# Second-pass gate and value products in three rounded-part products, with both splits on GpSimd and gelu's table loaded early

## The chip, the cores and the metric

One core of a Trainium2 chip runs the whole program. The metric is the device time of one execution in microseconds (us); three runs of the kernel before are shown, and one more execution was recorded by the hardware profiler.

## What is computed

The input x is 4 sequences of 2048 rows with 256 channels, all in float32. Four residual layers follow one another; the weights of the two feed-forward layers are the same. The third layer is the one that the change touches:

```
x = x + attention(layernorm(x))          # 16 heads, causal
x = x + ffn(layernorm(x))                # 256 -> 1024, butterfly, gelu, butterfly, -> 256
x = x + mixing(layernorm(x))             # below
x = x + ffn(layernorm(x))

mixing: new_state = x_t + state * d;  prev_t = state before row t
        v_in = x * time_mix_v + prev * (1 - time_mix_v)
        r_in = x * time_mix_r + prev * (1 - time_mix_r)
        out  = sigmoid(r_in @ Wr.T) * ((v_in @ Wv.T) @ Wo.T)
```

The key product of that layer is not used by its output.

## The kernel before

The program has four phases in a row on one core: a phase that folds the butterfly stages into one 256x1024 and one 1024x256 matrix and multiplies Wv and Wo into one 256x256 matrix (`w_vo`), the projections, the attention, and `block_passes`, in which the change lies. `block_passes` goes over 16 blocks of 512 rows twice. The first pass adds attention's output product and the first feed-forward layer, the second pass adds the mixing layer and the second feed-forward layer. The results of the first pass stay in SBUF (`x_all`).

Each of the five engines runs its own `body(first, b, j)` for the blocks in order; no scheduler moves anything. Within a body the front of the next block (`after`) is interleaved with the feed-forward part of the present one. TensorE's body is the list that matters: `turns_a` (transposes of the next block's normalised rows), `up` (8 hidden tiles, 6 matmuls each), `gate_product` and `layer_product` of the next block, three quarters of `down`, `turns_b`, and the last quarter of `down`.

In the second pass the next block's two products get their inputs from VectorE. `decay_sum` has four steps, put before the first four low halves of the hidden tiles (`low_half_of_hidden`): the scan over time, the difference, then `r_in` (in the buffer `num`), then `v_in` (in the buffer `inv_rows`); each of the last two signals `mixed`. TensorE waits for `mixed` alone and multiplies float32 operands: `rows_product` is 4 row groups by 2 channel halves, each recorded as two matmuls in the profile, so 16 a product. `gate_product` writes PSUM tile `d_w`, `layer_product` writes `d_turn`.

All other large products are made differently: an operand is rounded to a high part in the type fp32r, the rest is rounded to a low part, and three matmuls are made of the parts (`HALVES`: high x high, high x low, low x high). The first pass does this in its own branch of `layer_product`, with `a_t`, `a_low` and `wo_half`, 24 matmuls.

GpSimd's body takes the inverse standard deviations of two layer norms (`inverse_std`, a small add and a small power) and adds a bias row (`x_bias`, 4 instructions); in the first pass also `normalise` (one 128x1024 product) and `add_bias`. Its instructions run strictly in this order. ScalarE's body copies the transposed rows (`copy_a`), makes gelu and the rounded copy of each hidden tile (`gelus`), then the next block's sigmoid (`gate_of`) and the copies of its second transposes (`copy_b`). Sigmoid and gelu lie in different tables, so ScalarE loads a table ahead of each in every block of the second pass. A wait is on a semaphore's count, and the lines that wait or are waited for here are these:

```
wait(pe, gelu_done, HT * t + m - 1)            # up, before hidden tile m
wait(pe, mixed, 2 * t + 1)                     # gate_product;  2 * t + 2 in layer_product
wait(pe, h_low, HT * (t + 1))                  # down
wait(dve, w_ready, along(False, b, j))         # decay_sum, before r_in and v_in are written
```

Of the kernel before, what the change touches and what calls it, by code (L numbers as in the profile page):

```python
# [12 lines left out]
P = 128  # L13
# [1209 lines left out]
def block_passes(nc, k, w):  # L1223
# [4 lines left out]
    with ExitStack() as ctx:  # L1228
# [11 lines left out]
        x_bias = sb("x_bias", [P, 2, TT, D])  # L1240
        xn = sb("xn", [P, TT, D])
        gelu = sb("gelu", [P, RAW, BLK])
        wo_half, x_t, stats, mean_var, rstd = k.wo_half, k.x_t, k.stats, k.mean_var, k.rstd

        mix_t = num[:, 0]
        r_in = num[:, 1]
        v_in = inv
        mix_rows = sb("mix_rows", [P, TT, D])
        diff = sb("diff", [P, CT, BLK])
        state = sb("state", [P, CT, 1 + BLK])  # L1250
# [37 lines left out]
        summed = sem("summed")  # L1288
        diffed = sem("diffed")
        mixed = sem("mixed")  # L1290
        stored = [sem(f"stored{i}") for i in range(2)]
        block = ctx.enter_context(nc.Block())
        tiles = "b (n j p) c -> (b n) p j c"
# [72 lines left out]
        @block.gpsimd  # L1366
        def _(pool):
            inverse_std = lambda i, t: k.inverse_std(pool, i, t)

            def body(first, b, j):  # L1370
                t = along(first, b, j)
                z = j % 2
                after = following(first, b, j)
                if after and after[0]:
                    k.normalise(pool, t + 1)
                    k.add_bias(pool, t + 1)
                elif after:
                    inverse_std(0, after[1] * BPS + after[2])
                if t:
                    inverse_std(1, t)  # L1380
                wait(pool, x_ready, t - 1)
                wait(pool, xn_done[1], t + 1)
                for a in range(TT):
                    ins = pool.tensor_tensor(x_bias[:, z, a], x_mid[z][:, a], k.row_bias[:, 1], ALU.add)
                ins.then_inc(bias_done, 1)
            sequences(pool, body)

        @block.vector
        def _(dve):
# [46 lines left out]
            def last_inverse():  # L1436

                z = (GROUPS - 1) % 2
                wait(dve, k.sums_spread[z], 16 * (GROUPS // 2) * UNITS)
                wait(dve, k.inv_stored[z], 16 * ((GROUPS // 2) * UNITS - 1))  # L1440
                dve.reciprocal(k.inv_sums[:, z], k.sums[:, z]).then_inc(k.inv_ready, 1)

            def low_half_of_context(b, j):
                t = b * BPS + j
# [69 lines left out]
            def body(first, b, j):  # L1514
                after = following(first, b, j)
                later = after and following(*after)
                for m in range(HT):
                    if after and not after[0] and m < 4:
                        decay_sum(*after[1:], m)
                    low_half_of_hidden(first, b, j, m)  # L1520
                    if along(first, b, j) == 0 and m == 1:
                        last_inverse()
                    if after and after[0] and m == 2:
                        low_half_of_context(*after[1:])
                    if later and not later[0] and m == 4:
                        statistics_front(*later[1:])
                if later and not later[0]:
                    norm_front(*later[1:])
                if after:
                    front(*after)  # L1530
                    low_half_of_turned(*after)
                back(first, b, j)
            sequences(dve, body)

        @block.scalar
        def _(act):
            def copy_a(first, b, j):
                t = along(first, b, j)
                if first:
                    wait(act, scaled, t + 1)  # L1540
                    wait(act, w_ready, t)
                    act.activation(a_t[:], num[:, j % 2], ACT.Copy).then_inc(copied_a, 1)  # L1542
                else:
                    wait(act, turn_a, b * BPS + j + 1)
                    wait(act, diffed, CT * (b * BPS + j))
                    for c in range(CT):
                        ins = act.activation(mix_t[:, c], p_wide[:, c], ACT.Copy)  # L1547
                    ins.then_inc(copied_a, 1)

            def copy_b(first, b, j):  # L1550
                t = along(first, b, j)
                wait(act, turn_b, t + 1)
                wait(act, h_ready, HT * t)
                for c in range(CT):
                    act.activation(x_t[0][:, c], p_turn[:, c], ACT.Copy).then_inc(copied_b, 1)  # L1555

            def gate_of(first, b, j):
                if not first:
                    t = b * BPS + j
                    wait(act, r_ready, t + 1)  # L1560
                    wait(act, mixed, 2 * t + 2)
                    wait(act, w_read, along(first, b, j))
                    for a in range(2):
                        ins = act.activation(gate[:, 2 * a:2 * a + 2], p_w[:, 2 * a:2 * a + 2], ACT.Sigmoid)
                    ins.then_inc(gate_done, 1)

            def gelus(first, b, j, lo, hi):

                t = along(first, b, j)
                for m in range(lo, hi + (hi == HT)):  # L1570
                    if m < HT:
                        wait(act, h_ready, HT * t + m + 1)
                        wait(act, h_low, HT * t + m + 1 - RAW)
                        act.activation(gelu[:, m % RAW], p_h[:, m % 2], ACT.Gelu,  # L1574
                                       bias=k.hidden_bias[:, m:m + 1]).then_inc(gelu_done, 1)
                    if m > 0:
                        wait(act, gelu_done, HT * t + m)
                        act.activation(hidden[0][:, m - 1], gelu[:, (m - 1) % RAW], ACT.Copy).then_inc(h_high, 1)  # L1578

            def body(first, b, j):  # L1580
                after = following(first, b, j)
                if after:
                    copy_a(*after)
                gelus(first, b, j, 0, HT)
                if after:
                    gate_of(*after)
                    copy_b(*after)
            sequences(act, body)

        @block.tensor  # L1590
        def _(pe):
# [19 lines left out]
                ins.then_inc(turn_b, 1)  # L1611

            def rows_product(out, left, right):

                for a in range(TT):
                    for c in range(CT):
                        ins = pe.matmul(out[:, a], left[:, c, a * P:(a + 1) * P], right[:, c],  # L1617
                                        start=(c == 0), stop=(c == CT - 1))
                return ins

            def gate_product(first, b, j):
                if not first:
                    t = b * BPS + j
                    wait(pe, copied_a, along(first, b, j) + 1)
                    wait(pe, mixed, 2 * t + 1)
                    rows_product(p_w, r_in, k.w_r).then_inc(r_ready, 1)

            def layer_product(first, b, j):
                t = along(first, b, j)
                if first:  # L1630
                    wait(pe, low_a, t + 1)
                    wait(pe, w_read, t)
                    for a in range(TT):
                        for c in range(CT):
                            for l, r in HALVES:
                                ins = pe.matmul(p_w[:, a], (a_t, a_low)[l][:, c, a * P:(a + 1) * P],  # L1636
                                                wo_half[r][:, c], start=(c == 0 and l + r == 0),
                                                stop=(c == CT - 1 and l == 1))
                    ins.then_inc(w_ready, 1)
# [51 lines left out]

def memory_map(nc):
    m = Map()
    m.values = nc.sbuf_base
# [12 lines left out]
def shared_tensors(nc, k, w):  # L1707


    k.v_all = Shelf(nc, k.map.values, k.map.operands)("v_all", [P, UNITS, KB, GH * HD])  # L1710
    k.x_all = Shelf(nc, k.map.values, k.map.operands)("x_all", [P, NBLK, TT, D])
    even = Shelf(nc, k.map.operands, k.map.late)
# [176 lines left out]
def hybrid_block(nc, w):  # L1889
# [7 lines left out]
    with ExitStack() as ctx:  # L1897
# [7 lines left out]
        k.w_r = sb("w_r", [P, CT, D])  # L1905
        k.w_vo = sb("w_vo", [P, CT, D])
        k.setup_done = sem("setup_done")
        k.map = memory_map(nc)
        shared_tensors(nc, k, w)
# [36 lines left out]
```

## Time and profile before

| what | value |
|---|---|
| median of 3 runs | 2705.36 us (2701.89 to 2706.33) |
| profiled execution, own time | 2702.72 us |
| its span | 2701.0 us |
| TensorE busy | 2546.6 us, 94% |
| VectorE busy | 2103.1 us, 78% |
| ScalarE busy | 1697.6 us, 63% |
| GpSimd busy | 565.5 us, 21% |
| granted TensorE clock, mean | 0.98 |
| first pass | about 1764 to 2160 us |
| second pass | about 2160 to 2701 us |

The span is the recorded execution from its first to its last instruction; its own time adds 1.7 us around that. A share of busy time is a mean over stages with different limits. The second pass is the stage that the change touches, and it is read in the trace from the order of one block's instructions. A matmul's recorded end is modelled, so starts are compared with starts.

### The profile page before, as it was taken

The page shows a single profiled execution, that of the slowest core. Times are in us where ns is not written, and L with a number is a line of the kernel's source. Part 1 is how long each engine was busy: PE and PEld are TensorE (multiplying, and loading weights), DVE is VectorE, ACT ScalarE, POOL GpSimd, SP SyncE. Part 2 cuts the span into 40 slices and gives each one's busy share as a digit, 9 for nine tenths or more (in the row PEclk, how much of TensorE's full clock was granted, in tenths as well). Part 3 has the DMA queues.
Part 4 walks back from the last instruction along what each step waited for, and adds up shares of the span by engine and source line. Part 5 has one row for each costly group of instructions (what it writes and reads, how often), then busy time and mean ns, then how long its engine had stood idle before and what let it go on. Part 6 is the DMA issues. An engine that isn't in the chain of part 4 may idle for free. (4 is left out here: it accounts for less than half of the span.)

```text
span 2701.0 us, 49599 instructions
## 1 busy us (share of the span) xinstructions
PE 2546.6 (94%) x18484; PEld 1594.5 (59%) x18484; DVE 2103.1 (78%) x3093; ACT 1697.6 (63%) x3159; POOL 565.5 (21%) x1208
## 2 busy tenths in 40 slices
PE   3998899999999999999999999899999999999999
PEld 2875334443344334333433343379999998888888
DVE  7667999999999999999999999445454577777774
ACT  4442587777777777777777777744344445455444
POOL 0111121221121212121211122243423221112111
PEclk7997799999999999999999999999999999999999
DMA  6693330332133113312330330431111000000000
GB/s 133 243 305 142 56 57 15 65 61 42 30 61 65 34 38 61 65 21 51 61 61 16 60 61 14 138 98 54 42 43 36 17 1 24 17 17 17 16 16 24
DMA packets 116444, 160.39 MB, mean 59 GB/s; under 512 B 42155, under 2 KB 75694, under 8 KB 110062
## 3 DMA queue, kind: packets, MB, share of 16 engines
q1 hardware_dynamic: 102750, 152.73, 23.1%
q10 hardware_dynamic: 13456, 4.50, 0.8%
q8 instruction: 148, 2.42, 0.4%
q14 instruction: 90, 0.74, 0.1%
HBM read 94.14 MB, written 61.34 MB: 58 GB/s over the span
## 5 line engine op out<-in xcount | busy, mean ns | idle before, releaser
L1068 ACT ACTIVATE prob<-p_score 128x512 f32<-128x512 f32 x2176 | 1132.9, 606 | 372.5 <-PE p_score L1092 372.3
L965 DVE TENSOR_REDUCE part_max<-p_peak 128x2 f32<-128x1024 f32 x896 | 1060.8, 1216 | 80.0 <-PE p_peak L1125 73.8
L1092 PE MATMUL p_score<-q_op,k_op 50*128 50x512 f32 (+3 forms) x2560 | 868.2, 417 | 58.4 <-DVE part_max L965 16.6
L1125 PE MATMUL p_peak<-k_op,q_op 48*128 48x512 f32 (+3 forms) x2560 | 872.8, 436 | 13.1 <-DVE part_max L965 10.4
L1092 PEld LDWEIGHTS p_score<-q_op,k_op 50*128 50x128 f32 x2560 | 405.3, 186 | 582.9 <-DVE part_max L965 322.1
L1148 PE MATMUL p_out<-prob,v_op 128*32 128x512 f32 (+3 forms) x5120 | 587.8, 540 | 0.0
L1125 PEld LDWEIGHTS p_peak<-k_op,q_op 48*128 48x128 f32 x2560 | 401.9, 190 | 28.8 <-DVE part_max L965 24.1
L1666 PE MATMUL d_y<-down_half,d_hidden 128*128 128x256 f32 x3072 | 384.6, 285 | 4.8 <-DVE d_hidden L1460 4.7
L1666 PEld LDWEIGHTS d_y<-down_half,d_hidden 128*128 128x128 f32 x3072 | 373.2, 191 | 6.4 <-DVE d_hidden L1460 5.6
L1654 PE MATMUL d_h<-x_t,up_half 128*128 128x512 f32 x1536 | 362.4, 393 | 9.6 <-ACT d_gelu L1574 6.9
L1654 PEld LDWEIGHTS d_h<-x_t,up_half 128*128 128x128 f32 x1536 | 286.0, 189 | 75.0 <-ACT d_gelu L1574 13.7
L914 POOL TENSOR_SCALAR_AFFINE_SELECT prob<-prob 128x256 f32<-128x256 f32 (+1 forms) x448 | 194.5, 450 | 504.7 <-ACT prob L1068 504.7
L1460 DVE TENSOR_TENSOR d_hidden<-d_gelu,d_hidden 128x512 fp32r<-128x512 f32 x256 | 174.0, 701 | 120.4 <-ACT d_hidden L1578 120.4
L1555 ACT ACTIVATE x_t<-d_turn 128x512 fp32r<-128x512 f32 x62 | 33.7, 597 | 352.6 <-PE d_turn L1610 352.6
L1574 ACT ACTIVATE d_gelu<-d_h,hidden_bias 128x512 f32<-128x512 f32 x256 | 174.7, 689 | 81.3 <-PE d_h L1654 79.6
L1148 PEld LDWEIGHTS p_out<-prob,v_op 128*32 128x32 f32 x5120 | 107.4, 108 | 158.9 <-issue 81.6
L968 DVE TENSOR_REDUCE part_max<-p_peak 128x8 f32<-128x1024 f32 x128 | 153.4, 1219 | 28.6 <-PE p_peak L1125 28.2
L1578 ACT ACTIVATE d_hidden<-d_gelu 128x512 fp32r<-128x512 f32 x256 | 156.2, 623 | 0.0
L942 POOL TENSOR_SCALAR big<-neg_max 128x16 f32<-128x16 f32 x64 | 16.2, 254 | 667.4 <-DVE neg_max L1032 667.4
L1835 POOL TENSOR_SCALAR d_var_eps<-d_mean_var 128x4 f32<-128x4 f32 x48 | 15.3, 319 | 610.2 <-DVE d_mean_var L1397 605.9
L1116 PEld LDWEIGHTS p_peak<-above,pick 64*128 64x128 bf16 x1280 | 37.5, 95 | 152.6 <-DVE part_max L965 113.8
L1116 PE MATMUL p_peak<-above,pick 64*128 64x256 bf16 (+1 forms) x1280 | 114.8, 257 | 6.3 <-DVE part_max L965 2.9
(143 smaller groups left out, 2186.7 us busy)
## 6 DMA issues: line engine op xcount, KB each, us to landing
q_op<-q_parts SPq DMA_DIRECT2D x96, 256.0 KB, 7.8
k_op<-k_parts SPq DMA_DIRECT2D x96, 256.0 KB, 7.8
q_parts<-a_parts SPq DMA_DIRECT2D x32, 512.0 KB, 3.8
k_parts<-a_parts SPq DMA_DIRECT2D x32, 512.0 KB, 5.7
ctx<-o_t SPq DMA_DIRECT2D x64, 256.0 KB, 2.6
x_early<-in_L_attn_a_x SPq DMA_DIRECT2D x16, 512.0 KB, 6.3
num<-ctx SPq DMA_DIRECT2D x64, 128.0 KB
inv_rows<-inv SPq DMA_DIRECT2D x64, 128.0 KB
```

The lines of the kernel that those rows point to most:

```text
L914: ins = pool.affine_select(out=part, in_=part, compare_op=ALU.is_ge, fill=0.0, base=0, pattern=[[0, part.shape[1]], [1, P]], channel_multi ...
L965: dve.tensor_reduce(part_max[:, g, 2 * p:2 * p + 2, at], tile, AX.X, ALU.max)\
L968: dve.tensor_reduce(part_max[:, g, 2 * p:2 * p + 2, SLOTS - 1:SLOTS + 3], tile.rearrange("p b (x w) -> p b x w", w=P), AX.X, ALU.max)\
L1068: act.activation(prob[:, i % ST.PBUF, par, :], p_s[:, ST.place(z, s, par)], ACT.Exp, scale=SCALE)\
L1092: return pe.matmul(out[:, at:at + n], k_op[z][half(par, ROWS), p, kb * P:(kb + 1) * P], q_op[z][half(par, ROWS), p, q0:q0 + n], start=True ...
L1125: return pe.matmul(bank[:, at:at + n], q_op[y][half(par, PROD), p, q0:q0 + P], k_op[y][half(par, PROD), p, key:key + n], start=start, stop ...
L1148: return pe.matmul(p_o[32 * h:32 * h + 2 * HD, q0:q0 + n], v_op[y][:, kb, h, :], prob[:, slot, h % 2, at:at + n], start=start, stop=stop, ...
L1460: dve.tensor_tensor(hidden[1][:, m], gelu[:, m % RAW], hidden[0][:, m], ALU.subtract)\
L1574: act.activation(gelu[:, m % RAW], p_h[:, m % 2], ACT.Gelu, bias=k.hidden_bias[:, m:m + 1]).then_inc(gelu_done, 1)
L1578: act.activation(hidden[0][:, m - 1], gelu[:, (m - 1) % RAW], ACT.Copy).then_inc(h_high, 1)
L1654: ins = pe.matmul(p_h[:, m % 2], k.up_half[l][:, c, m * P:(m + 1) * P], x_t[r][:, c], start=(c == 0 and l + r == 0), stop=(c == CT - 1 and ...
L1666: ins = pe.matmul(p_y[:, a], hidden[l][:, m, a * P:(a + 1) * P], k.down_half[r][:, m], start=(m == 0 and l + r == 0), stop=(m == HT - 1 an ...
```

## The change

`rows_product` now takes both operands as pairs of parts and makes the three products of `HALVES`; the first pass, `gate_product` and `layer_product` all call it. GpSimd makes the parts of `r_in` and of `v_in`: a rounded copy of 128x1024 elements, then, after a wait for that copy, the subtraction of 128x1024 elements, which is written over `r_in` and `v_in` themselves. TensorE waits for the subtraction (`mixed_low`) where it waited for `mixed`. The parts of the two weight matrices are made once, in the last body of the first pass: the high parts by ScalarE into `wo_half`, the low parts by VectorE over the raw weights. The high parts of `r_in` and `v_in` lie in `a_t` and `a_low`, which the first pass no longer needs. ScalarE makes a gelu of one column into `spare` at the start of a body whose following block is in the second pass, ahead of `copy_a`. `w_r` and `w_vo` get other addresses, with no instruction for it.

```diff
+            def split_mixed(b, j, i):
+                n = 2 * (b * BPS + j) + i + 1
+                wait(pool, mixed, n)
+                wait(pool, w_ready, along(False, b, j))
+                apart(pool)
+                pool.tensor_copy(mix_high[i][:], (r_in, v_in[:])[i]).then_inc(mixed_high, 1)
+                wait(pool, mixed_high, n)
+                pool.tensor_tensor(mix_low[i][:], (r_in, v_in[:])[i], mix_high[i][:], ALU.subtract).then_inc(mixed_low, 1)
...
                 ins.then_inc(bias_done, 1)
+                if after and not after[0]:
+                    for i in range(2):
+                        split_mixed(*after[1:], i)
...
+            def low_half_of_squares():
+                for i, raw in enumerate((k.w_r, k.w_vo)):
+                    wait(dve, squares_high, i + 1)
+                    dve.tensor_tensor(k.square_low[i][:], raw[:], square_high[i][:], ALU.subtract)\
+                        .then_inc(squares_low, 1)
...
+            def gelu_table(first, b, j):
+                if not first:
+                    t = b * BPS + j
+                    act.activation(spare[:, t:t + 1], k.hidden_bias[:, 0:1], ACT.Gelu)
+
+            def high_half_of_squares():
+                wait(act, w_ready, NBLK)
+                for i, raw in enumerate((k.w_r, k.w_vo)):
+                    act.activation(square_high[i][:], raw[:], ACT.Copy).then_inc(squares_high, 1)
...
                 after = following(first, b, j)
+                if (first, b, j) == (True, *LAST):
+                    high_half_of_squares()
                 if after:
+                    gelu_table(*after)
                     copy_a(*after)
...
                 for a in range(TT):
                     for c in range(CT):
-                        ins = pe.matmul(out[:, a], left[:, c, a * P:(a + 1) * P], right[:, c],
-                                        start=(c == 0), stop=(c == CT - 1))
+                        for l, r in HALVES:
+                            ins = pe.matmul(out[:, a], left[l][:, c, a * P:(a + 1) * P], right[r][:, c],
+                                            start=(c == 0 and l + r == 0), stop=(c == CT - 1 and l == 1))
...
-                    wait(pe, mixed, 2 * t + 1)
-                    rows_product(p_w, r_in, k.w_r).then_inc(r_ready, 1)
+                    wait(pe, mixed_low, 2 * t + 1)
+                    if t == 0:
+                        wait(pe, squares_low, 2)
+                    rows_product(p_w, (mix_high[0], mix_low[0]), (square_high[0], k.square_low[0])).then_inc(r_ready, 1)
...
-                    wait(pe, mixed, 2 * (b * BPS + j) + 2)
-                    rows_product(p_mix, v_in, k.w_vo).then_inc(w_ready, 1)
+                    wait(pe, mixed_low, 2 * (b * BPS + j) + 2)
+                    rows_product(p_mix, (mix_high[1], mix_low[1]), (square_high[1], k.square_low[1]))\
+                        .then_inc(w_ready, 1)
```

The order of GpSimd's instructions around the end of a block of the second pass, before (`x_bias` belongs to the present block; the two pairs behind it are the inverse standard deviations of a later block's first norm and the next block's second norm):

```order
L1384 TENSOR_TENSOR d_x_bias<-d_x_mid,row_bias 128x256 [waits d_xn_done1,d_x_ready]
L1384 TENSOR_TENSOR d_x_bias<-d_x_mid,row_bias 128x256 x3
L1835 TENSOR_SCALAR d_var_eps<-d_mean_var 128x4 [waits d_stats_done0]
L1837 TENSOR_TENSOR d_rstd<-d_var_eps,minus_half 128x4 [waits d_eps_added0]
L1835 TENSOR_SCALAR d_var_eps<-d_mean_var 128x4 [waits d_stats_done1]
```

The same place in the changed program (`num` is `r_in`, `inv_rows` is `v_in`, `d_a_t` and `d_a_low` are their high parts):

```order
L1404 TENSOR_TENSOR d_x_bias<-d_x_mid,row_bias 128x256 [waits d_xn_done1,d_x_ready]
L1404 TENSOR_TENSOR d_x_bias<-d_x_mid,row_bias 128x256 x3
L1386 CAST d_a_t<-num 128x1024 [waits d_mixed,d_w_ready]
L1388 TENSOR_TENSOR d_mix_low_28225<-num,d_a_t 128x1024 [waits d_mixed_high]
L1386 CAST d_a_low<-inv_rows 128x1024 [waits d_mixed,d_w_ready]
L1388 TENSOR_TENSOR d_mix_low_28226<-inv_rows,d_a_low 128x1024 [waits d_mixed_high]
L1883 TENSOR_SCALAR d_var_eps<-d_mean_var 128x4 [waits d_stats_done0]
L1885 TENSOR_TENSOR d_rstd<-d_var_eps,minus_half 128x4 [waits d_eps_added0]
L1883 TENSOR_SCALAR d_var_eps<-d_mean_var 128x4 [waits d_stats_done1]
```

Four instructions of 128x1024 elements now stand between the bias and the inverse standard deviations.

ScalarE's instructions from one block's sigmoid to the next block's first gelus, before:

```order
L1564 ACT_TABLE_LOAD
L1564 ACTIVATE d_diff<-d_w 128x512 x2
L1555 ACTIVATE x_t_84<-d_turn 128x512 x2
L1547 ACTIVATE num<-d_w 128x512 x2
L1574 ACT_TABLE_LOAD
L1574 ACTIVATE d_gelu<-d_h,hidden_bias 128x512 x2
```

and in the changed program:

```order
L1595 ACT_TABLE_LOAD
L1595 ACTIVATE d_diff<-d_w 128x512 x2
L1586 ACTIVATE x_t_88<-d_turn 128x512 x2
L1602 ACT_TABLE_LOAD
L1602 ACTIVATE d_spare<-hidden_bias 128x1
L1578 ACTIVATE num<-d_w 128x512 x2
L1616 ACTIVATE d_gelu<-d_h,hidden_bias 128x512 x2
```

The load of gelu's table has moved from behind the copy into `num` (`copy_a`) to ahead of it, with the one-column gelu that calls for it.

## Rows read from the trace of the kernel before

**Rows 1.** Busy time by stretch, the second pass: us, engines, granted clock, DMA.

```profile
2160.00:2700.00 540.00, 528.95 (x3254) 476.89 (x3253) 370.20 (x770) 256.88 (x402) 95.25 (x130) 1.00 0.05 16
```

**Rows 2.** The chain that ended last, in order of time: start us, us, what.

```profile
1797.79 10.91 PE d_h L1654 x48
1811.55 8.67 PE d_y L1666 x72
...
2165.33 10.94 PE d_h L1654 x48
...
2390.32 8.46 PE d_h L1654 x36
2398.77 3.45 PE d_w L1617 x16
...
2405.68 8.63 PE d_y L1666 x72
```

**Rows 3.** Timeline of one later block of the second pass: start us, us, engine.

```profile
2386.89 3.02 PE L1654 MATMUL d_h<-x_t,up_half 128*128 128x512 f32 x12
2387.18 1.09 ACT L1547 ACTIVATE num<-d_w 128x512 f32<-128x512 f32 x2 [2.65 <-PE d_w L1600]
...
2388.28 1.28 ACT L1574 ACT_TABLE_LOAD   x1
...
2400.39 0.50 POOL L1835 TENSOR_SCALAR d_var_eps<-d_mean_var 128x4 f32<-128x4 f32 x1 [16.02 <-DVE d_mean_var L1397]
...
2400.98 1.32 POOL L1837 TENSOR_TENSOR d_rstd<-d_var_eps,minus_half 128x4 f32<-128x4 f32 x1
...
2405.72 1.29 DVE L1480 TENSOR_TENSOR d_diff<-d_turn,d_diff 128x512 f32<-128x512 f32 x2 [1.94 <-PE d_turn L1617]
...
2411.82 1.38 DVE L1404 TENSOR_SCALAR d_xn<-d_x_mid,d_mean_var,d_rstd 128x256 f32<-128x256 f32 x4 [1.60 <-issue]
```

**Rows 4.** Timeline of VectorE while the second pass's first block is prepared.

```profile
2166.52 0.06 DVE L1414 MEMSET d_state<- 128x2 f32 x1 [0.74 <-ACT num L1547]
...
2171.80 1.41 DVE L1432 SCALAR_TENSOR_TENSOR num<-d_diff,channel,d_state 128x512 f32<-128x512 f32 x2
...
2173.13 0.68 DVE L1460 TENSOR_TENSOR d_hidden<-d_gelu,d_hidden 128x512 fp32r<-128x512 f32 x1
2173.73 1.41 DVE L1432 SCALAR_TENSOR_TENSOR inv_rows<-d_diff,channel,d_state 128x512 f32<-128x512 f32 x2
```

**Rows 5.** Groups of GpSimd's instructions by line and shape: busy us, mean ns.

```profile
L1384 POOL TENSOR_TENSOR d_x_bias<-d_x_mid,row_bias 128x256 f32<-128x256 f32 x64 | 45.0, 734 | 25.9 <-DVE d_xn L1404 25.9
...
L1819 POOL TENSOR_TENSOR num<-num,inv_rows 128x1024 f32<-128x1024 f32 x16 | 38.5, 2404 | 24.9 <-DMA inv_rows<-inv 20.4 <-POOLq L764 3.3 <-issue 1.2
...
L905 POOL COPY v_op<-v_all 128x1024 f32<-128x1024 f32 x16 | 16.6, 1038 | 9.0 <-PE p_out L1148 9.0
```

**Rows 6.** Timeline, first pass, its first blocks: VectorE and GpSimd together, then TensorE.

```profile
1779.88 2.40 POOL L1819 TENSOR_TENSOR num<-num,inv_rows 128x1024 f32<-128x1024 f32 x1 [5.30 <-DMA inv_rows<-inv]
1780.12 2.72 DVE L1460 TENSOR_TENSOR d_hidden<-d_gelu,d_hidden 128x512 fp32r<-128x512 f32 x1 [0.67 <-ACT d_hidden L1578]
...
1783.38 1.17 POOL L1829 TENSOR_TENSOR x_all<-x_all,row_bias 128x256 f32<-128x256 f32 x1
1783.89 1.21 DVE L1460 TENSOR_TENSOR d_hidden<-d_gelu,d_hidden 128x512 fp32r<-128x512 f32 x1
...
1784.51 1.18 POOL L1829 TENSOR_TENSOR x_all<-x_all,row_bias 128x256 f32<-128x256 f32 x1
...
1785.16 3.02 PE L1666 MATMUL d_y<-down_half,d_hidden 128*128 128x256 f32 x23 [2.10 <-DVE d_hidden L1460]
```

**Rows 7.** TensorE as the first pass begins (timeline), then busy time by stretch.

```profile
1766.30 4.58 PE L1654 MATMUL d_h<-x_t,up_half 128*128 128x512 f32 x12 [2.65 <-PEq L764]
...
1767.00:1770.00 3.00, 3.00 (x9) 2.35 (x8) 0.00 (x0) 1.35 (x2) 3.00 (x4) 0.50 0.20 59
...
1783.00:1786.00 3.00, 0.90 (x8) 0.85 (x8) 3.00 (x4) 0.00 (x0) 3.00 (x4) 1.00 0.34 111
```

More of the change, by code:

```diff
@@ L1242, in block_passes @@
         gelu = sb("gelu", [P, RAW, BLK])
+        spare = sb("spare", [P, NBLK])
         wo_half, x_t, stats, mean_var, rstd = k.wo_half, k.x_t, k.stats, k.mean_var, k.rstd
@@ L1247, in block_passes @@
         v_in = inv
+        lows = Shelf(nc, k.map.late, k.map.attention_early)
+        lows("d_mix_space", [P, CT, BLK])
+        mix_high = [a_t, a_low]
+        mix_low = [lows(f"d_mix_low{i}", [P, CT, BLK], F32R) for i in range(2)]
+        square_high = wo_half
         mix_rows = sb("mix_rows", [P, TT, D])
@@ L1290, in block_passes @@
         mixed = sem("mixed")
+        mixed_high = sem("mixed_high")
+        mixed_low = sem("mixed_low")
+        squares_high = sem("squares_high")
+        squares_low = sem("squares_low")
         stored = [sem(f"stored{i}") for i in range(2)]
@@ L1516, in body @@
                 later = after and following(*after)
+                if (first, b, j) == (True, *LAST):
+                    low_half_of_squares()
                 for m in range(HT):
@@ L1581, in body @@
                 after = following(first, b, j)
+                if (first, b, j) == (True, *LAST):
+                    high_half_of_squares()
                 if after:
+                    gelu_table(*after)
                     copy_a(*after)
@@ L1632, in layer_product @@
                     wait(pe, w_read, t)
[L1633 to L1639, printed above, removed]
+                    rows_product(p_w, (a_t, a_low), wo_half).then_inc(w_ready, 1)
                 else:
                     wait(pe, low_b, CT * t)
-                    wait(pe, mixed, 2 * (b * BPS + j) + 2)
-                    rows_product(p_mix, v_in, k.w_vo).then_inc(w_ready, 1)
+                    wait(pe, mixed_low, 2 * (b * BPS + j) + 2)
+                    rows_product(p_mix, (mix_high[1], mix_low[1]), (square_high[1], k.square_low[1]))\
+                        .then_inc(w_ready, 1)
             def up(first, b, j):
@@ L1693, in memory_map @@
     m = Map()
-    m.values = nc.sbuf_base
+    m.squares = -(-nc.sbuf_base // 32) * 32
+    m.values = m.squares + 4 * 1024
     m.operands = m.values + 64 * 1024
@@ L1707, in shared_tensors @@
 def shared_tensors(nc, k, w):
+    squares = Shelf(nc, k.map.squares, k.map.values)
+    k.w_r = squares("w_r", [P, CT, D])
+    k.w_vo = squares("w_vo", [P, CT, D])
+    squares = Shelf(nc, k.map.squares, k.map.values)
+    k.square_low = [squares(f"square_low{i}", [P, CT, D], F32R) for i in range(2)]
     k.v_all = Shelf(nc, k.map.values, k.map.operands)("v_all", [P, UNITS, KB, GH * HD])
@@ L1904, in hybrid_block @@
         k.channel = sb("channel", [P, 5, CT])
-        k.w_r = sb("w_r", [P, CT, D])
-        k.w_vo = sb("w_vo", [P, CT, D])
         k.setup_done = sem("setup_done")
```

## The prediction

> **What bounds the kernel now.** The page's table of engines says TensorE 94%, but that is a mean over four phases, so I read the second pass by itself: TensorE is busy for 529 of 540 us there, at the full granted clock [rows 1]. The chain that ended last, next, runs through TensorE alone in this pass and shows one block as a list: `up` (d_h), the gate's product (d_w), the values' product (d_turn), `down` (d_y) [rows 2]. The reader is to see three things in it. The uninterrupted `up` is 48 matmuls in 10.91 to 10.94 us, as in the first pass and in the first block of the second; in the 15 later blocks it falls apart and its last 36 matmuls take 8.46. The two float32 products take 3.45 each. And the first pass makes its product of parts, 24 matmuls, between the end of `up` and the start of `down`: 1811.55 - 1797.79 - 10.91 = 2.85 us.
>
> The timeline of a later block says why `up` falls apart: ScalarE copies `num` until 2388.27, loads gelu's table for 1.28 us, and only then makes the first gelu, without which TensorE may not start the third hidden tile [rows 3]. From here on I count from the start of a block's `up` (2386.89). The gate's product begins at 2398.77 - 2386.89 = 11.88 and `down` at 2405.68 - 2386.89 = 18.79 [rows 2, 3].
>
> **The gains.** With no table in the way `up` ends at 10.94, not 11.88: 0.94 a block, in 15 blocks; the first block has no load there. ScalarE has been idle for 2.65 us ahead of that copy, so 1.28 of table and a one-column gelu fit [rows 3].
>
> The Trainium skill (ScalarE: Activation LUTs, What ACT_TABLE_LOAD costs) counts 2.66 us for a switch of tables, the drain behind it included. By that the load would stick out of the idle stretch by a few tenths, at most 5 us over 16 blocks by my estimate; the row says 1.28 and the trace decides.
>
> Two products of parts for two float32 products save 2 x (3.45 - 2.85) = 1.20 a block. If nothing else moved, a block would win 2.1 us and the pass some 33.
>
> **What it adds, and where.** The inputs now pass through GpSimd, one after the other: rounded copy, subtraction, rounded copy, subtraction. The subtraction of 128x1024 has a twin, 2.40 us. A rounded copy has none: below, the plain copy of the same size, 1.04; above, the two-input instruction, 2.40 [rows 5]. I take 1.04, since it reads one input, as that row does, and keep both ends.
>
> When can it begin? The first block of the pass has no table load and shows what VectorE does after the change: `r_in` is ready at 2171.80 + 1.41 - 2165.33 = 7.88, the low half that follows runs to 8.48, `v_in` is ready at 9.81 [rows 2, 4]. I take 8.0 for `r_in`. Alone, copy and subtraction would need 3.4 us, to 11.7, which is already past 10.94.
>
> They are not alone: VectorE is in the densest part of its body. Where that happened in the first pass, the rows show turn and turn about. A low half that takes 0.68 [rows 4] started 0.24 after GpSimd's product of 128x1024, took 2.72 and ended 0.56 behind its end; then GpSimd's 0.73-us instructions took 1.17 and VectorE's 1.21, each ending 0.55 to 0.59 behind the other's. TensorE then sat for 2.10 us until the low halves were done [rows 5, 6]. So each instruction lasts, from the other's end, 0.56 (VectorE, 128x512), 0.62 (the same for `r_in`'s and `v_in`'s halves, 1.41 a pair), and for GpSimd its own length less 0.15 (0.59 for 0.73): 2.25 the subtraction, 0.89 the copy.
>
> The Trainium skill (SBUF — State Buffer, Who interferes with whom) has this as a rule against the change: a VectorE instruction with two SBUF inputs and a GpSimd instruction that reads SBUF shut each other out for a whole instruction, whichever came first. The trace agrees for the pairs above; the rounded copy against `v_in`'s instructions is in no row. Without the rule the time would be that of the second rival.
>
> The walk by these durations:
> - `r_in` ready 8.0; the low half behind it ends 8.6; GpSimd's copy ends 9.5; `v_in`'s first half 10.1; GpSimd's subtraction 12.35. **The gate's product can start at 12.4**, 1.5 after `up` is done, and ends about 15.5.
> - `v_in`'s second half waited for the subtraction and ends at 13.0. A low half slips in (13.6), GpSimd's copy ends 14.5, a low half 15.05, the second subtraction 17.3. **The values' product starts at 17.4.**
> - It takes 2.85, and 0.27 for a fresh start after a wait (8.46 for 36 matmuls where 36/48 of 10.92 is 8.19 [rows 2]): `down` at 20.5.
>
> That is 20.5 - 18.79 = +1.7 a block against today: both gains are spent on two waits of 1.5 and 1.9 us. For 15 blocks +25.5. The first block had no gain to take: 20.5 against 10.94 + 6.91 = 17.85 is +2.65, and VectorE's two subtractions of weights (0.68 each) come just before its scan, where it now waits 0.74 us [rows 4]: +0.6. In all +28.8 us.
>
> What is behind it on each queue. On VectorE the last three low halves end near 19.1, before `down` wants them. On GpSimd the inverse standard deviation for a later block, today at 2400.39 and ready 1.9 us later [rows 3], now waits behind the second subtraction and is ready near 19.3; VectorE's norm that needs it ends near 20.7, 0.2 after `down` starts, when VectorE should turn to the gate. VectorE's part from there ends today at 2413.20, while TensorE wants it after 72 matmuls of `down`, at 2414.31 [rows 2, 3]: 1.1 us of room, so 0.2 costs nothing. ScalarE's seventh gelu on waits for freed buffers, some 3 us, and its sigmoid for the gate's product; it is done near 18. ScalarE's two copies of weights lie in its idle stretch. The other addresses of the weights cost nothing.
>
> The sum is 2702.7 + 28.8 = 2731.5 for the profiled execution, which lies 2.6 under the median; on the median 2705.4 + 28.8 = **2734**.
>
> **Rivals.**
> - *The rounded copy costs what a two-input instruction costs* (2.40). It stands twice on the path to the values' product: 2 x 1.36 = 2.7 a block, 16 blocks, 43.5 more: 2778. Against it: the copy row has 1.04. For it: no row shows GpSimd writing fp32r.
> - *The two engines do not shut each other out here*, the case on the other side. Then copy and subtraction end at 11.7 and the next pair, started at once, at 15.25; `down` starts at 15.3 + 0.27 + 2.85 = 18.4, 0.4 earlier than today. 15 x -0.4 and +1.15 for the first block give -4.8: 2701. It decides where GpSimd's four instructions stay under 7.3 us in all. For it: VectorE's instruction for `r_in` and `v_in` is of another kind than those in the rows. Against it: the low halves between them are of the very kind that was shut out.
> - *The clock falls.* The first wait of 2.65 us of the first pass was followed by a stretch at 0.50, half of full speed (1.2 GHz), and 12 matmuls took 4.58 where they take 3.02; after the 2.10 us wait it stayed at 1.00 [rows 3, 6, 7]. Mine are 1.5 and 1.9, close together. If each block lost 1.56, 25 us more: 2759.
>
> **How the numbers follow.** Forecast 0.66, slow copy 0.11, no shutting out 0.14, clock 0.09. The forecast's own range is 2722 to 2752: a copy of 0.9 to 1.5 us moves it by -4 to +15, and one more turn lost to a VectorE half adds 9. The range of 2702 to 2768 takes in the clock and half of the case of no shutting out; outside lie the slow copy and the other half, 0.18. About 0.2%, 5.4 us, can be told from no change. Slower is forecast, slow copy and clock, 0.86; the remaining 0.14 straddles the limit at -4.8: same 0.08, faster 0.06.
>
> **What would show it.** Right: `up` as 48 matmuls in 10.9 us in all blocks; 24 matmuls and about 2.85 a product; two waits of TensorE per block for GpSimd's subtraction, near 1.5 and 1.9; GpSimd's subtractions recorded longer than 2.40 and VectorE's low halves and `v_in` instructions at up to 2.9 us beside them. Wrong: a rounded copy of 2 us or more alone; low halves still at 0.69 beside GpSimd's work; a granted clock under 1.00 in the pass; TensorE waiting for VectorE's norm rather than for GpSimd.

## The result and the profile after

The changed kernel takes 2731.09 us (median of 4 runs, 2730.25 to 2732.45); the kernel before took 2704.78 beside it (4 runs, 2701.89 to 2706.33). The ratio is 1.0097, 95% interval 1.0083 to 1.0112: slower, by 26.3 us, with 2734 forecast in a range of 2702 to 2768.

| what | before | after |
|---|---|---|
| profiled execution, own time, us | 2702.72 | 2731.09 |
| its span, us | 2701.0 | 2729.3 |
| TensorE busy, us | 2546.6 | 2532.1 |
| GpSimd busy, us | 565.5 | 698.2 |
| one later block of the second pass, us | 31.79 | 33.39 |

The second pass by itself, same columns as [rows 1]: the stretch is 28 us longer, and in it TensorE works 15 us less.

```profile
2160.00:2728.00 568.00, 513.79 (x3514) 473.37 (x3512) 436.50 (x773) 262.86 (x420) 226.58 (x194) 1.00 0.04 15
```

The chain that ended last, as [rows 2]. Before, it ran through TensorE but for the head of each later block, where it passed through ScalarE's copy, the table and the first gelu, here ahead of the 36 matmuls at 2390.32 of [rows 2]:

```profile
2387.67 0.59 ACT num L1547
2388.28 0.31 ACT L1574
...
2389.58 0.70 ACT d_gelu L1574
```

Now it leaves TensorE in each block after the first 12 matmuls of `up`, goes through ScalarE's rounded copy, VectorE (a low half, the difference, `num`, `inv_rows`) and GpSimd's second copy and subtraction, and returns to TensorE with the values' product, 24 matmuls:

```profile
2432.95 2.75 PE d_h L1696 x12
...
2441.39 4.23 DVE inv_rows L1455 x2
2445.77 1.35 POOL d_a_low L1386
2447.19 2.69 POOL d_mix_low L1388
2450.02 3.06 PE d_turn L1662 x24
2453.08 8.63 PE d_y L1708 x72
```

The timeline of one later block, against [rows 3]; its `up` starts at 2432.70, and the walk is counted from there:

```profile
2430.35 1.28 ACT L1602 ACT_TABLE_LOAD   x1
...
2432.70 11.14 PE L1696 MATMUL d_h<-x_t,up_half 128*128 128x512 f32 x48
...
2439.38 1.41 DVE L1455 SCALAR_TENSOR_TENSOR num<-d_diff,channel,d_state 128x512 f32<-128x512 f32 x2
2440.71 0.68 DVE L1489 TENSOR_TENSOR d_hidden<-d_gelu,d_hidden 128x512 fp32r<-128x512 f32 x1
2440.95 1.34 POOL L1386 CAST d_a_t<-num 128x1024 fp32r<-128x1024 f32 x1 [10.61 <-DVE num L1455]
2441.31 4.30 DVE L1455 SCALAR_TENSOR_TENSOR inv_rows<-d_diff,channel,d_state 128x512 f32<-128x512 f32 x2
2442.37 2.69 POOL L1388 TENSOR_TENSOR d_mix_low<-num,d_a_t 128x1024 fp32r<-128x1024 f32 x1
2445.20 0.36 PE L1662 MATMUL d_w<-wo_half,d_a_t 128*128 128x256 f32 x1 [1.36 <-POOL d_mix_low L1388]
2445.53 2.12 DVE L1489 TENSOR_TENSOR d_hidden<-d_gelu,d_hidden 128x512 fp32r<-128x512 f32 x2
2445.77 1.34 POOL L1386 CAST d_a_low<-inv_rows 128x1024 fp32r<-128x1024 f32 x1 [0.71 <-DVE inv_rows L1455]
2446.31 0.69 ACT L1616 ACTIVATE d_gelu<-d_h,hidden_bias 128x512 f32<-128x512 f32 x1 [2.58 <-DVE d_hidden L1489]
2447.19 2.68 POOL L1388 TENSOR_TENSOR d_mix_low<-inv_rows,d_a_low 128x1024 fp32r<-128x1024 f32 x1
...
2450.02 0.35 PE L1662 MATMUL d_turn<-wo_half,d_a_low 128*128 128x256 f32 x1 [1.73 <-POOL d_mix_low L1388]
2450.60 1.33 POOL L1885 TENSOR_TENSOR d_rstd<-d_var_eps,minus_half 128x4 f32<-128x4 f32 x1
2452.02 1.38 DVE L1427 TENSOR_SCALAR d_mix_rows<-x_all,d_mean_var,d_rstd 128x256 f32<-128x256 f32 x4 [0.39 <-issue]
```

Both gains are there: the table is loaded before the block and `up` is one group of 48. Both waits are there too, 1.36 and 1.73 us for GpSimd's subtractions. Between them lies what [rows 6] showed in the first pass: the pair of `v_in` instructions, 1.41 in [rows 4], lasts 4.30, since its second half waits out GpSimd's subtraction; the low halves behind it wait out the second copy. The groups of the second pass, as [rows 5], say the same of all 16 blocks:

```profile
L1455 DVE SCALAR_TENSOR_TENSOR num<-d_diff,channel,d_state 128x512 f32<-128x512 f32 x32 | 22.6, 748 | 0.0
L1455 DVE SCALAR_TENSOR_TENSOR inv_rows<-d_diff,channel,d_state 128x512 f32<-128x512 f32 x32 | 68.9, 2191 | 0.0
L1388 POOL TENSOR_TENSOR d_mix_low<-num,d_a_t 128x1024 fp32r<-128x1024 f32 x16 | 43.1, 2691 | 1.3
L1386 POOL CAST d_a_t<-num 128x1024 fp32r<-128x1024 f32 x16 | 21.4, 1339 | 168.7 <-DVE num L1455 168.7
L1662 PE MATMUL d_w<-wo_half,d_a_t 128*128 128x256 f32 x128 | 37.4, 292 | 21.8 <-POOL d_mix_low L1388 20.5 <-issue 1.4
L1662 PE MATMUL d_turn<-wo_half,d_a_low 128*128 128x256 f32 x128 | 37.2, 290 | 27.8 <-POOL d_mix_low L1388 27.8
```

The same form of instruction costs VectorE 748 ns for `r_in` and 2191 for `v_in`. TensorE's two waits sum to 20.5 + 27.8 = 48.3 us.

The pass's first block, against [rows 4]: the two subtractions of weights end as the scan may begin.

```profile
2166.07 0.68 DVE L1469 TENSOR_TENSOR square_low<-w_r,wo_half 128x512 fp32r<-128x512 f32 x1
...
2167.41 2.46 DVE L1442 TENSOR_TENSOR_SCAN d_state<-channel,d_state,num 128x512 f32<-128x512 f32 x2
...
2172.18 1.41 DVE L1455 SCALAR_TENSOR_TENSOR num<-d_diff,channel,d_state 128x512 f32<-128x512 f32 x2
```

Where the 28.3 us between the two spans lie: +22.5 in 14 later blocks, +1.64 in the last that holds products, +2.34 in the first block, +0.37 before the pass (TensorE's first `d_h` at 2165.46 after 2165.09), and +1.47 behind the last products, in the last `down`. That last piece is a lower clock. Both kernels wait 2.61 us for the last low half there (2712.75 - 2699.22 - 10.92 after, 2685.88 - 2672.35 - 10.92 before), and what follows differs, as the clock column (third from the end) of the two stretches says, in the kernel after and then in the kernel before:

```profile
2713.70:2717.10 3.40, 3.40 (x19) 3.40 (x18) 0.00 (x0) 0.00 (x0) 0.00 (x0) 0.51 0.00 0
```

```profile
2686.00:2690.00 4.00, 4.00 (x34) 4.00 (x35) 0.00 (x0) 0.00 (x0) 0.00 (x0) 1.00 0.00 0
```

Among the ten experiments' profiles the clock fell there in seven (e1, e2, e3, e5, e6, e7, e10) and stayed in three (e4, e8, e9). e1 has no split and e9 has one, so it does not go with the splits; I count it as no part of the change, though no run here shows why it falls in one execution and not in another.

### The profile page after: what moved, and what is told of

Read it like the earlier page. It is cut to its first block and busy times, and to the rows that moved or that the text cites. A ratio compares the mean times of both kernels' runs of the same rounds, so it can differ in the third digit from the quotient of the medians.

```text
span 2729.3 us, 50227 instructions
## 1 busy us (share of the span) xinstructions
PE 2532.1 (93%) x18740; PEld 1591.3 (58%) x18740; DVE 2168.6 (79%) x3095; ACT 1703.8 (62%) x3177; POOL 698.2 (26%) x1272
## 5 line engine op out<-in xcount | busy, mean ns | idle before, releaser
L1125 PE MATMUL p_peak<-k_op,q_op 48*128 48x512 f32 (+3 forms) x2560 | 873.1, 437 | 13.0 <-DVE part_max L965 10.4
L1125 PEld LDWEIGHTS p_peak<-k_op,q_op 48*128 48x128 f32 x2560 | 402.5, 191 | 28.8 <-DVE part_max L965 24.1
L1489 DVE TENSOR_TENSOR d_hidden<-d_gelu,d_hidden 128x512 fp32r<-128x512 f32 x256 | 193.9, 778 | 116.2 <-ACT d_hidden L1620 116.2
L1484 DVE TENSOR_TENSOR x_t<-d_turn,x_t 128x512 fp32r<-128x512 f32 x62 | 39.9, 686 | 97.2 <-ACT x_t L1586 97.2
```

Of the source, the lines that this page charges most:

```text
L1125: return pe.matmul(bank[:, at:at + n], q_op[y][half(par, PROD), p, q0:q0 + P], k_op[y][half(par, PROD), p, key:key + n], start=start, stop ...
L1489: dve.tensor_tensor(hidden[1][:, m], gelu[:, m % RAW], hidden[0][:, m], ALU.subtract)\
```

## The experiments

My theory: the products of parts and the early table give about 2 us a block; two splits in a row on GpSimd, beside VectorE's two-input instructions, take more than that back, nearly all of it by the subtractions. Rivals: the table load is worth little or much more; GpSimd's work costs nothing but its place in line; the copy is the slow part. "Period" is the time from block to block in the second pass's trace, 31.79 us before and 33.39 after.

**e1, the early table alone**, in the kernel before.

```diff
+            def gelu_table(first, b, j):
+                if not first:
+                    t = b * BPS + j
+                    act.activation(spare[:, t:t + 1], k.hidden_bias[:, 0:1], ACT.Gelu)
...
                 if after:
+                    gelu_table(*after)
                     copy_a(*after)
```

> The kernel before with one part of the change, the early load of gelu's table. Theory (both gains are real, and GpSimd's chain is what eats them): up is uninterrupted in all 16 blocks, 0.94 us less in each of 15, 14 us in all: about 2691. Rival (TensorE would only meet the next wait, for mixed or for VectorE's norm): no change, 2705.

Measured: 2694.87 us, ratio 0.9963 (0.995 to 0.9975), 10.4 less than before; period 31.05, so 0.74 a block. The chain shows `up` whole in later blocks:

```profile
2446.55 10.89 PE d_h L1662 x48
2457.44 3.45 PE d_w L1625 x16
```

The mechanism holds and the size was 0.2 too large; why, is told below.

**e2, the change without the early table.**

```diff
                 if after:
-                    gelu_table(*after)
                     copy_a(*after)
```

> The changed kernel without the early load. Theory (the products wait for GpSimd's chain, which begins when r_in is ready, so a late up hides in that wait): r_in is ready at 8.4 instead of 8.1 us after the start of up, everything behind it 0.3 us later in 15 blocks: about +4.5 on the changed kernel, 2736. Rival (the parts of the change add up): +14, 2745.

Measured: 2737.42, ratio 1.0119 (1.0105 to 1.0133), 6.3 more than the changed kernel; period 33.72 (+0.33). The table, worth 0.74 in e1, is worth under half of that here: the chain of this kernel, too, passes through `inv_rows` and GpSimd to the values' product, so most of what TensorE saves in `up` it spends waiting. Its profiled execution (2739.17) owes 1.5 us of its length to one block, the pass's first: TensorE waited 1.38 and 1.77 us for the splits there, as the changed kernel does, and the granted clock (third column from the end) then fell, which it did in none of the 15 other blocks:

```profile
2186.00:2190.00 4.00, 4.00 (x23) 4.00 (x23) 2.52 (x7) 0.00 (x0) 0.57 (x1) 0.58 0.00 0
```

**e3, values' product in parts only; e4, gate's product in parts only.** The other product stays float32, and the parts of its weights are left out.

```diff
-                    for i in range(2):
-                        split_mixed(*after[1:], i)
+                    split_mixed(*after[1:], 1)     # e4: 0
...
-                    wait(pe, mixed_low, 2 * t + 1)
...
+                    wait(pe, mixed, 2 * t + 1)
+                    whole_product(p_w, r_in, k.w_r).then_inc(r_ready, 1)     # e4: so the values'
```

> The changed kernel with the gate's product back in float32: only the values' input is split on GpSimd, while TensorE makes the gate's product. Theory: the gate's product starts at 10.94 us after the start of up and lasts 3.45; the one split is shut out twice and ends near 14.2, just in time; down starts near 17.3 to 17.5, against 18.79 in the kernel before: 1.3 to 1.5 us less in 15 blocks, 0.5 in the first, 20 to 23 us in all: about 2683, faster than both kernels. Rival (the second split is late whatever goes before it, so its wait of near 2 us stays): about 2710.

> The changed kernel with the values' product back in float32: only the gate's input is split on GpSimd. Theory: the gate's product starts at 12.4 us and ends at 15.5, the float32 product ends near 18.95, 0.2 later than in the kernel before in 15 blocks and 1.4 in the first: about 2709. Rival (one split of either kind costs the same): near 2683, as with the values alone.

Measured: e3 2690.39, ratio 0.9947 (0.9933 to 0.996), period 30.78; e4 2709.64, ratio 1.0017 (1.0008 to 1.0026), period 32.03. Against e1's 31.05 the values' split alone wins 0.27 a block, the gate's alone loses 0.98, and both together lose 2.34: 1.6 more than the sum. The timeline of the changed kernel puts that on the order: there the first subtraction holds up the making of `v_in`, and GpSimd can begin the second split only after both. The gate's input has no time to be split; the values' input has the gate's product, 3.45 us, to hide under. e3 missed its expected 2683 because of the copy, in its timeline:

```profile
2392.58 1.29 DVE L1488 TENSOR_TENSOR d_hidden<-d_gelu,d_hidden 128x512 fp32r<-128x512 f32 x2
2392.83 1.94 POOL L1386 CAST d_a_low<-inv_rows 128x1024 fp32r<-128x1024 f32 x1 [12.54 <-DVE inv_rows L1454]
2393.78 1.40 DVE L1414 BATCH_NORM_STATS2 d_stats<-x_all 128x6 f32<-128x256 f32 x4
```

It was issued inside the first low half and let the second one pass as well. The subtraction ended at 2397.20, and by the chain TensorE stood idle for 0.10 us and then took 3.09 us for a product that takes 2.85 in e9, below: 0.34 of the 0.35 us by which this block is longer than e9's.

**e5, the kernel before with the four GpSimd instructions added and no engine waiting for what they make**, but for VectorE, which waits (`wait(dve, mixed_low, 2 * t)`) before it writes the next block's `r_in` and `v_in`; by then they are long done.

```diff
+            def split_mixed(b, j, i):
...
+                pool.tensor_copy(part[:], (r_in, v_in[:])[i]).then_inc(mixed_high, 1)
...
+                pool.tensor_tensor(part[:], (r_in, v_in[:])[i], part[:], ALU.subtract).then_inc(mixed_low, 1)
```

> The kernel before with GpSimd's four split instructions added and nobody waiting for them: float32 products, late table, the subtraction written over the high part. Theory (VectorE and GpSimd shut each other out): VectorE's low halves end near 19.2 us after the start of up instead of 15.1, after down's start at 18.79, and its norm near 21.0 instead of 17.0; TensorE waits about 0.45 for d_hidden and about 0.55 for the second norm's rows: 1.0 us a block, 16 us in all, about 2721. Rival (they run side by side; only TensorE's own wait for the parts costs): no change, 2705, and low halves at 0.69 us.

Measured: 2724.43, ratio 1.0068 (1.0054 to 1.0081), +19.9 us; period 33.04. TensorE waits for neither split, and still the block grows by 1.25 us, because VectorE is held up:

```profile
2408.31 4.31 DVE L1448 SCALAR_TENSOR_TENSOR inv_rows<-d_diff,channel,d_state 128x512 f32<-128x512 f32 x2
2409.37 2.70 POOL L1380 TENSOR_TENSOR d_a_t<-num,d_a_t 128x1024 fp32r<-128x1024 f32 x1
...
2413.32 0.69 ACT L1590 ACTIVATE d_gelu<-d_h,hidden_bias 128x512 f32<-128x512 f32 x1 [2.13 <-DVE d_hidden L1476]
```

Both products still start as before (11.73 and 15.18 into the block). But the low halves behind the `v_in` pair are late and ScalarE waits 2.13 us for a buffer, so `down` starts 0.85 later, waiting for its first hidden tiles; the rest is lost at the second norm, for which TensorE also waits now. That rest, 0.4 us, is not the shutting out alone: GpSimd takes the later block's inverse deviation only behind its second subtraction, 0.37 us after the variance was there (2416.86 against 2416.49), and VectorE's norm waits for it. The 0.85 ahead of `down` has no such part. So this run shows the shutting out to be a cost of its own, and not only a matter of who waits for the split or of GpSimd's place in line.

**e6, the gains alone**: e1 with both products made from parts that lie there already.

```diff
-                    rows_product(p_w, r_in, k.w_r).then_inc(r_ready, 1)
+                    parts_product(p_w).then_inc(r_ready, 1)
...
-                    rows_product(p_mix, v_in, k.w_vo).then_inc(w_ready, 1)
+                    parts_product(p_mix).then_inc(w_ready, 1)
```

> The kernel before with the early table, and both products of the second pass made in three products of the first pass's last operands, with no split at all; TensorE still waits for r_in and v_in. It leaves out the multiplication of r_in and v_in, so the mixing layer's result is not that of the reference. Theory: both gains come in full, 0.94 + 1.20 us in 15 blocks and 1.2 in the first, 33 us: about 2671. Rival (without GpSimd's work another wait, VectorE's norm or ScalarE's sigmoid, takes a good part back): 2685 or more.

Measured: 2672.97, ratio 0.9881 (0.9868 to 0.9895); period 29.83, so 1.22 under e1. The two gains are worth 1.96 a block, 31.6 us in all.

**e10, the change with the copies and without the subtractions.**

```diff
                 pool.tensor_copy(mix_high[i][:], (r_in, v_in[:])[i]).then_inc(mixed_high, 1)
-                wait(pool, mixed_high, n)
-                pool.tensor_tensor(mix_low[i][:], (r_in, v_in[:])[i], mix_high[i][:], ALU.subtract).then_inc(mixed_low, 1)
...
-                    wait(pe, mixed_low, 2 * t + 1)
+                    wait(pe, mixed_high, 2 * t + 1)
```

> The changed kernel with GpSimd's two subtractions left out; TensorE waits for the copies and multiplies the high parts where the low parts stood, so the low parts of r_in and v_in are left out of the result. Theory (the subtractions, 2.25 us each plus a turn lost to VectorE, make both waits, and the copies alone fit): the gate's product starts near 10.98 and the values' product behind it, as with the gains alone: near 2674. Rival (any pass through GpSimd, with its handshake, keeps TensorE waiting): the copies end near 9.6 and 12.9, or later; a wait of a microsecond a block would give 2690.

Measured: 2680.40, ratio 0.9909 (0.9895 to 0.9922); period 30.28, no wait at either product, but 6 us more than the expected 2674.

```profile
2444.51 1.34 POOL L1386 CAST d_a_t<-num 128x1024 fp32r<-128x1024 f32 x1 [9.93 <-DVE num L1453]
2444.86 2.19 DVE L1453 SCALAR_TENSOR_TENSOR inv_rows<-d_diff,channel,d_state 128x512 f32<-128x512 f32 x2
```

With e1 and e6 this gives one way to split the block: 31.79 before, -0.74 the table, -1.22 the products, +0.45 the copies (e10 less e6; they delay VectorE's second norm, so the second transposes start 9.0 us after `down` instead of 8.62), +3.11 the subtractions (after less e10): 33.39. The terms add up because each is a difference between two neighbours in this row of kernels; in another order they would differ, as e2 shows for the table, and the copies' 0.45 lies in a wait for the second norm that the changed kernel does not have.

**e7, e8, e9: three ways to make e3 better.** e7 makes `v_in` right behind `r_in`; e8 makes `v_in` ahead of `r_in`; e9 moves the norm's statistics from behind hidden tile 4 to behind tile 3, so that they follow the low half in which the copy is issued. In e8 the counts that GpSimd and TensorE wait for are changed with the order.

```diff
 e7, on e3
-                    if after and not after[0] and m < 4:
+                    if after and not after[0] and m < 3:
                         decay_sum(*after[1:], m)
+                        if m == 2:
+                            decay_sum(*after[1:], 3)
 e8, on e7
-                    m, out = ((2, r_in), (1, v_in))[step - 2]
+                    m, out = ((1, v_in), (2, r_in))[step - 2]
 e9, on e3
-                    if later and not later[0] and m == 4:
+                    if later and not later[0] and m == 3:
```

> The values-only kernel, where the copy waited for two low halves and the split ended at 14.55 us after the start of up, 0.1 behind the gate's product. Here VectorE makes v_in right behind r_in and the low half that stood between them after both. Theory (a split late by tenths costs TensorE that and a fresh start): v_in is ready 0.6 earlier, the split ends near 14.0 to 14.3 while the float32 gate's product runs to 14.4, and the values' product starts without a wait: 0.2 to 0.35 us a block less, near 2686. Rival (the gap is no wait for the split): as the values-only kernel, 2690.

> As the kernel before this one, but v_in is made ahead of r_in, so that GpSimd's split of v_in begins some 1.4 us earlier and r_in's second half is made while GpSimd has the copy. Theory: the copy holds r_in back to about 10.2, still before up ends at 10.98; the subtraction ends near 12.5, well ahead of 14.4; a block lasts 31.05 - 0.60 = 30.45 us: near 2685. Rival on the other side (r_in's second half loses its turn to the subtraction as v_in's did in the changed kernel, and is ready near 13): the gate's product starts 2 us late, near 2715.

> The values-only kernel with one step of VectorE moved: the statistics of a later block's rows, which read one SBUF operand, stand ahead of the fifth low half instead of behind it. In the values-only kernel GpSimd's copy let two low halves pass, though it was issued during the first. Theory (two-input instructions of VectorE keep the copy out, the statistics do not): the copy runs from the fourth low half's end at 10.6 to 11.5 us after the start of up, the subtraction to about 13.9, before the float32 gate's product ends at 14.4; no wait for the values' product, a block 30.45 instead of 30.78: near 2685. Rival (the copy is slow for a reason of its own, or the statistics keep it out too): no change from 2690.

Measured: e7 2689.32, ratio 0.9943 (0.993 to 0.9957), period 30.79, as e3; e8 2701.21, ratio 0.9987 (0.9979 to 0.9996), period 31.60; e9 **2684.42, ratio 0.9921 (0.9908 to 0.9935)**, period 30.43, which beats both kernels. The copy of e7, then that of e9:

```profile
2449.34 1.90 DVE L1488 TENSOR_TENSOR d_hidden<-d_gelu,d_hidden 128x512 fp32r<-128x512 f32 x3
2449.59 2.54 POOL L1386 CAST d_a_low<-inv_rows 128x1024 fp32r<-128x1024 f32 x1 [11.95 <-DVE inv_rows L1454]
...
2451.14 1.41 DVE L1414 BATCH_NORM_STATS2 d_stats<-x_all 128x6 f32<-128x256 f32 x4
```

```profile
2389.74 1.34 POOL L1386 CAST d_a_low<-inv_rows 128x1024 fp32r<-128x1024 f32 x1 [12.64 <-DVE inv_rows L1454]
2390.09 1.40 DVE L1414 BATCH_NORM_STATS2 d_stats<-x_all 128x6 f32<-128x256 f32 x4
2391.15 2.36 POOL L1388 TENSOR_TENSOR d_mix_low<-inv_rows,d_a_low 128x1024 fp32r<-128x1024 f32 x1
```

e7's copy was issued 0.6 us earlier in its block than e3's and ended where e3's did: it let three low halves pass. In e3, e7 and e9 the copy ends 0.99 us after the statistics begin (2394.77, 2452.13 and 2391.08). e9 brings the statistics forward, and in 15 blocks the values' product then waits for nothing. The sixteenth checks it: it has no later block, so no statistics; there the copy in e9 was passed by two more low halves, and TensorE waited 1.02 us:

```profile
2632.95 1.89 DVE L1488 TENSOR_TENSOR d_hidden<-d_gelu,d_hidden 128x512 fp32r<-128x512 f32 x3
2633.20 2.54 POOL L1386 CAST d_a_low<-inv_rows 128x1024 fp32r<-128x1024 f32 x1 [12.64 <-DVE inv_rows L1454]
```

e8 failed for a reason that neither its theory nor its rival named. Its split was done at 12.4 in the block, ahead of need, but the subtraction now fell on the low halves:

```profile
2396.14 2.70 POOL L1388 TENSOR_TENSOR d_mix_low<-inv_rows,d_a_low 128x1024 fp32r<-128x1024 f32 x1
2396.53 4.06 DVE L1488 TENSOR_TENSOR d_hidden<-d_gelu,d_hidden 128x512 fp32r<-128x512 f32 x3
...
2399.48 0.69 ACT L1617 ACTIVATE d_gelu<-d_h,hidden_bias 128x512 f32<-128x512 f32 x1 [3.40 <-DVE d_hidden L1488]
```

So ScalarE got its buffers late, and `down` and the second norm were late in turn. Early enough for TensorE is not enough; what VectorE has to do in those 2.7 us decides.

## Why the prediction was right

By its own steps:

- **`up` ends at 10.94, 0.94 gained a block.** Mechanism right (48 matmuls, one group), size off: e1 measured 0.74. I subtracted a length that the chain counts from 2165.33 from a distance counted from the first matmul's record, 2165.09 in that block, and 2386.89 in the other. The slip is 0.24, and it is in the first block's +2.65 as well, which measured +2.34. Nothing behind the load of the table delays ScalarE: it takes 1.28, the one-column gelu starts 0.02 behind its end, and both lie inside the idle stretch. And the chain of the kernel before did not run through TensorE alone, as the prediction has it: its own next paragraph says what ScalarE does there.
- **1.20 from two products of parts.** e6 measured 1.22.
- **The rounded copy at 1.04 alone, 0.89 after a wait.** The copy lasts 1.34 in the changed kernel, and ends 0.90 us after the low half before it (2442.29 against 2441.39). The price of 2.40 fell.
- **The walk.** Predicted and measured (block of 2432.70): `r_in` ready 8.0 and 8.09; low half 8.6 and 8.69; copy 9.5 and 9.59; gate's product 12.4 and 12.50; values' product 17.4 and 17.32; `down` 20.5 and 20.38 by the chain. Its waits, 1.5 and 1.9, are 1.36 and 1.73 in the trace. Its rule of turn and turn about came out in this order of instructions; e3 and e7 show that it is no general one, so there was some luck in the copy's place.
- **+1.7 a block, 25.5 for 15 blocks.** Measured 24.2 (22.5 + 1.64).
- **+0.6 for the subtractions of weights: failed.** The scan did start 0.4 later (1.95 into the block, 1.5 before), but the low half behind it had stood waiting 0.31 for ScalarE in the kernel before, which takes up most of that, and `r_in` is ready at 8.13, as before (8.12). The term is nothing.
- **What is behind it.** Inverse deviation ready 19.3, measured 19.23; norm done 20.7, measured 20.70; the gelu's wait some 3 us, measured 2.58. No product or `down` waits for these.
- **The sum.** 28.8 forecast; the two profiled executions are 28.3 apart, the medians 26.3 (the one profiled before lay 2.1 under its median). The 28.3 agrees better than the terms do, and that is luck: the blocks came to 26.5 (24.2 + 2.34), and the rest is the fall of the clock in the last `down` (1.47) and the 0.37 ahead of the pass. That start lies between 2162.8 and 2168.1 in the twelve profiled executions, so 0.37 is not read as the change's.

The rivals: *slow copy* fell with the 1.34. *No shutting out* fell: the `v_in` pair takes 4.30, and e5 pays 19.9 us for instructions that TensorE does not wait for. (That rival's 11.7 is not 8.0 + 3.4; it holds 0.3 that the prediction does not list. The trace has 0.16 from `r_in` to the copy and 0.08 from the copy to the subtraction.) *The clock* stayed at 1.00 through the 16 blocks of the changed kernel, although TensorE waited twice in each; it was under 1.00 only in the last `down`, behind the last products. That does not rule the rival out: in e2 the same two waits were followed by 0.58 once.

The Trainium skill (SBUF — State Buffer, Who interferes with whom), on which the walk leaned, agrees with the trace in that a two-input VectorE instruction and GpSimd's copy or subtraction wait for the whole of each other: the second half of `v_in`, 0.75 alone, took 2.85 beside the subtraction. On who goes first ("Issue order, not op shape, decides who blocks"), e3 and e7 differ from it by the recorded starts: their copies were passed by low halves that began later, and the measurement decides.

## What to carry to other kernels

Moving work to an engine with idle time is paid on the engine beside it: look at what VectorE does in the very microseconds in which GpSimd would run, and price both at turns, not at their lengths alone. Of two operands to be split, take the one with a product ahead of it to hide under; here one split of two, with the statistics put where the copy could run beside them, turned +26 us into -21, of which the early table alone is 10. Count distances in a block from one kind of zero, the chain's or the timeline's, not from both.

## What the runs showed of the hardware that I had not expected

- *A waiting GpSimd copy can be passed over more than once.* Issued inside a low half, it ran 1.34 us where an instruction for `v_in` or the statistics came next (after, e9), 1.94 where one more low half did (e3), 2.54 where two more did (e7). But the second copies of the changed kernel and of e10 took 1.34 and 1.35 with a low half next; there VectorE had just been held up by GpSimd. In the last block of e3 and e9, without statistics, the copy took 2.54. Turn and turn about, as the prediction had it, does not describe e3 and e7. What decides was not settled.
- *VectorE's statistics do not hold GpSimd up*, as e9 had counted on: the subtraction beside them took 2.35 to 2.36 us (e3, e7, e9), 2.69 behind an instruction for `v_in`.
- *The clock falls after the same wait or not*: 2.61 us of waiting ahead of the last `down` was followed by 0.51 in one profile and by 1.00 in another. Two waits of 1.4 and 1.7 to 1.8 us were followed by 1.00 in all 16 blocks of the changed kernel and by 0.58 in the first of e2.
